# A graph network on one core: the own half of a 25-tile product made at another place for 15 tiles

## The diff under test

Behind the layernorm of groups 0, 1 and 2, TensorE turns h of each tile and makes its own half of hp; ScalarE copies both out of PSUM, and SyncE stores them in memory (`hp_own`, `hp_turned`). `dense(1)` stands behind these products in TensorE's program. In the hp stage SyncE loads both back for tiles 10 to 24; TensorE makes only the neighbour half and the bias there, and VectorE adds the loaded own half in the PSUM bank before ScalarE takes the relu. Tiles 0 to 9 go as before. The rest of the diff renumbers semaphores.

```diff
+        EARLY = [range(T)[some_of(k)] for k in range(TI - 2)]
+        NA = sum(len(tiles) for tiles in EARLY)
+        LOW = min(EARLY[-1])
...
+            def keep_early():
+                for s in range(2):
+                    sp.wait_ge(ab[f"stored{s}"], 16 * STORED[s])
+                for k, tiles in enumerate(EARLY):
+                    for u, t in enumerate(tiles):
+                        a = k * UN + u
+                        sp.wait_ge(L["thp"]["out"], a + 1)
+                        sp.dma_start(hp_own[t], tile_in[:, a % 2, :]).then_inc(ab[f"stored{a % 2}"], 16)
+                        sp.dma_start(hp_turned[t], tile_T[:, a % 2, 0:D]).then_inc(ab[f"stored{a % 2}"], 16)
+            def load_early():
+                for s in range(2):
+                    sp.wait_ge(ab[f"stored{s}"], all_stored(s))
+                for b in range(NB):
+                    sp.wait_ge(ranked[b], 16 * OWN[b])
+                sp.wait_ge(ab["counted"], counted_by(BLOCKS - 1))
+                sp.wait_ge(whole, 2)
+                sp.wait_ge(kept, 16)
+                for t in range(LOW, T):
+                    if t - LOW >= 8:
+                        sp.wait_ge(ds["hp"], 1 + (t - LOW) // 4 * 4 - 4)
+                    s = hp_loaded(t)[0][0]
+                    sp.dma_start(G[:, (t - LOW) % 8, :], hp_own[t]).then_inc(s, 16)
+                    sp.dma_start(H[:, t, 0:D], hp_turned[t]).then_inc(s, 16)
...
                 if n == 0:
+                    keep_early()
                     keep_x()
                     rank_blocks()
+                    load_early()
                     keep_own()
...
+            def early_turned(a):
+                act.wait_ge(L["thp"]["turned"], a + 1)
+                if a >= 2:
+                    act.wait_ge(ab[f"stored{a % 2}"], 16 * (STORED[a % 2] + a // 2 * 2))
+                act.activation(tile_T[:, a % 2, 0:D], ps_T[a % 2][:, 0:D], ACT.Copy).then_inc(L["thp"]["lhs"], 1)
+            def early_own(k):
+                early_turned(k * UN)
+                for a in range(k * UN, (k + 1) * UN):
+                    if a + 1 < (k + 1) * UN:
+                        early_turned(a + 1)
+                    act.wait_ge(L["thp"]["mm"], a + 1)
+                    act.activation(tile_in[:, a % 2, :], ps_o[a % 2][:, :], ACT.Copy).then_inc(L["thp"]["out"], 1)
             root(0)
             for k in range(TI - 2):
                 root(k + 1)
                 rows_h(k)
                 if k:
                     second(k - 1)
+                early_own(k)
...
             def pool_turned(t):
-                act.wait_ge(S["turned"], t + 1)
-                act.activation(H[:, t, :], ps_T[t % 2][:, :], ACT.Copy).then_inc(S["lhs"], 1)
+                act.wait_ge(S["turned"], NA + t + 1)
+                lo = 0 if t < LOW else D
+                act.activation(H[:, t, lo:HID], ps_T[t % 2][:, lo:HID], ACT.Copy).then_inc(S["lhs"], 1)
             def pool_out(t):
-                act.wait_ge(S["mm"], t + 1)
+                if t < LOW:
+                    act.wait_ge(S["mm"], hp_products(t))
+                else:
+                    act.wait_ge(ds["hp"], 1 + t - LOW + 1)
                 act.activation(acc512[:, POOL_AT[t], :], ps_o[t % 4][:, :], ACT.Relu).then_inc(S["out"], 1)
...
-                    for k in range(KH):
+                    for k in range(KH) if t < LOW else range(KD, KH):
                         of = ...
                         mm = pe.transpose(ps_T[s][:, k * P:(k + 1) * P], of, ident[:, :])
...
-                    for k in range(KH):
+                    for k in range(KH) if t < LOW else range(KD, KH):
                         mm = pe.matmul(bank[:, :], H[:, t, k * P:(k + 1) * P], w_hp[:, k, :], start=False, stop=k == KH - 1)
...
+            def early_products(a):
+                S = L["thp"]
+                w(pe, S["out"], a - 1)
+                pe.wait_ge(S["lhs"], a + 1)
+                for c in range(KD):
+                    mm = pe.matmul(ps_o[a % 2][:, :], tile_T[:, a % 2, c * P:(c + 1) * P], w_hp[:, c, :], start=c == 0, stop=c == KD - 1)
+                mm.then_inc(S["mm"], 1)
+            for k in range(len(EARLY)):
+                early_turn(k, 0)
+                for u in range(UN):
+                    if u + 1 < UN:
+                        early_turn(k, u + 1)
+                    early_products(k * UN + u)
+            pe.wait_ge(L["thp"]["out"], NA)
             dense(1)
             pool()
...
+            for t in range(LOW, T):
+                (loaded, base), n = hp_loaded(t)
+                ve.wait_ge(loaded, base + n)
+                ve.wait_ge(L["thp"]["mm"], hp_products(t))
+                ve.tensor_tensor(ps_o[t % 4][:, :], ps_o[t % 4][:, :], G[:, (t - LOW) % 8, :], ALU.add)\
+                    .then_inc(ds["hp"], 1)
```

More of the change, by code:

```diff
@@ L99, in build_gnn @@
         own_rows = dram("own_rows", [T, P, HID])
+        hp_own = dram("hp_own", [T, P, HID])
+        hp_turned = dram("hp_turned", [T, P, D])
         spill = dram("spill", [SPILLS, P, REC], I32)
@@ L314, in some_of, with all_stored, hp_products, hp_loaded @@
             return slice((TI - 1 - k) * UN, (TI - k) * UN)
+        EARLY = [range(T)[some_of(k)] for k in range(TI - 2)]
+        NA = sum(len(tiles) for tiles in EARLY)
+        LOW = min(EARLY[-1])
+        STORED = [(T + 1) // 2, T // 2]
+        KEPT0 = 16 + 16 * 2 * sum(1 for t in range(LOW, T) if (t - LOW) // 4 % 2)
+        OUT0 = 16 * 2 * sum(1 for t in range(LOW, T) if (t - LOW) // 4 % 2 == 0)
+        def all_stored(s):
+            return 16 * (STORED[s] + 2 * len(range(s, NA, 2)))
+        def hp_products(t):
+            return NA + t + 1
+        def hp_loaded(t):
+            c = (t - LOW) // 4
+            return (kept, 16) if c % 2 else (self_out, 0), 16 * 2 * sum(1 for v in range(LOW, T) if (v - LOW) // 4 in range(c % 2, c + 1, 2))
         def sum_bank(j, t):
@@ L370, in build_gnn @@
         srcs = sems("srcs", "in dve")
-        ds = sems("ds", "bias part1 rest part2 part3 used mm out rows sent")
+        ds = sems("ds", "hp part1 rest part2 part3 used mm out rows sent")
         block_in = [sem(f"block_in{b}") for b in range(NB)]
@@ L592, in keep_x @@
                 sp.dma_start(x_kept[:, :], x_flat).then_inc(kept, 16)
+            def keep_early():
[21 more added lines that the diff above has]
+                    sp.dma_start(H[:, t, 0:D], hp_turned[t]).then_inc(s, 16)
             def keep_own():
                 for q in range(DIRECT, T):
-                    sp.wait_ge(L["thp"]["out"], T + q - DIRECT + 1)
+                    sp.wait_ge(L["thp"]["out"], NA + T + q - DIRECT + 1)
                     sp.dma_start(own_rows[q], H[:, tile_at(q), :]).then_inc(self_out, 16)
-                sp.wait_ge(self_out, 16 * (T - DIRECT))
+                sp.wait_ge(self_out, OUT0 + 16 * (T - DIRECT))
             def self_rows(q):
@@ L664, in block_to @@
                 sp.dma_start(to[:, 0:(z - a) * P], adj_ranked[hb][t * P:(t + 1) * P, :]).then_inc(s, 16)
-            sp.wait_ge(kept, 32)
+            sp.wait_ge(kept, KEPT0 + 16)
             block_to(last_block[NB], kept, T - 1, 0)
@@ L689, in _ @@
             block_to(last_block[0], ranked[3], T - 2, 1)
-            sp.wait_ge(kept, 48)
+            sp.wait_ge(kept, KEPT0 + 32)
             block_to(last_block[1], kept, T - 1, 1)
@@ L760, in scatter @@
                 for k, t in enumerate(order):
-                    po.wait_ge(L[ph]["out"], k + 1)
+                    po.wait_ge(L[ph]["out"], (NA if ph == "thp" else 0) + k + 1)
                     po.indirect_dma_start(out=table, out_offset=bass.IndirectOffsetOnAxis(ap=node_of[:, t:t + 1], axis=0),
@@ L1098, in _ @@
             S = L["thp"]
+            for s in range(2):
+                act.wait_ge(ab[f"stored{s}"], all_stored(s))
             spilled(1)
@@ L1103, in pool_in @@
                 folded_in(1, t)
-                w(act, S["turned"], t - 1)
+                if t >= 2:
+                    act.wait_ge(S["turned"], NA + t - 1)
                 act.activation(tile_in[:, t % 2, 0:D], acc256[:, t, :], ACT.Identity, scale=rdeg[:, t:t + 1])\
@@ L1136, in own @@
             def own(q):
-                act.wait_ge(L["thp"]["mm"], T + q - DIRECT + 1)
+                act.wait_ge(L["thp"]["mm"], hp_products(T - 1) + q - DIRECT + 1)
                 act.activation(H[:, tile_at(q), :], ps_o[q % 5][:, :], ACT.Copy).then_inc(L["thp"]["out"], 1)
@@ L1391, in turn_next @@
                     pe.wait_ge(S["in"], t + 1)
-                    w(pe, S["lhs"], t - 1)
-                    for k in range(KH):
+                    if t >= 2:
+                        pe.wait_ge(S["lhs"], NA + t - 1)
+                    for k in range(KH) if t < LOW else range(KD, KH):
                         of = H[:, t, k * P:(k + 1) * P] if k < KD else tile_in[:, s, (k - KD) * P:(k - KD + 1) * P]
@@ L1398, in pool @@
                 turn_next(0)
-                pe.wait_ge(ds["bias"], 1)
+                pe.wait_ge(ds["hp"], 1)
```

(37 more changed lines are left out.)

## What the kernel has to compute

```python
h = relu(layernorm(x))                                   # 3125 x 256
msum = segment_sum(h[src], dst, n)
h1 = h @ W1_self + (msum / clip(deg, 1)) @ W1_neigh + b1  # 3125 x 512
hp = relu(h1 @ W_pool + b_pool)                          # 3125 x 512
hmax = segment_max(hp[src], dst, n)
...
```

## Where the time went without the edit

| what | us |
|---|---|
| median of 3 runs | 2683.89 (2683.45 to 2687.07) |
| profiled execution, its own time | 2678.08 |
| profiled execution, span of the records | 2676.1 |
| TensorE busy over the span | 2031.2 (76%) |
| TensorE busy, 1100 to 1180 us, in each 20 us | 19.95, granted clock 1.00 |
| TensorE busy, 780 to 840 us | 0, granted clock 0.50 |
| fp32 product of 128x512 in the hp stage, x200 | 0.594 each, overlapping |
| VectorE add of 128x512 fp32 from PSUM to SBUF, x181 | 0.684 each |
| a 384 KB block from memory, issue to landing | 3.0 to 4.9 |
| an 800 KB block to memory, issue to landing | 5.5 |
| 1024 KB of rows to memory, issue to landing | 4.0 |
| last scatter of `table_hp` ends | 1188.3 |

### Profiler output for the unedited kernel

One profiled execution on the slowest core, in us unless ns is written; L12 is line 12 of the kernel. 1 busy time (PEld: TensorE's weight loads), 2 busy tenths in 40 slices (PEclk: granted clock), 3 DMA queues, 4 the chain that ended last, 5 costly groups with the idle time before them and its releaser, 6 DMA issues.

```text
span 2676.1 us, 32172 instructions
## 1 busy us (share of the span) xinstructions
PE 2031.2 (76%) x10914; PEld 1301.6 (49%) x10968; DVE 1599.3 (60%) x2947; ACT 555.8 (21%) x1123; POOL 1499.6 (56%) x1487
## 2 busy tenths in 40 slices
PE   7998355546753989897999999978998526576576
PEld 4554244434322878443444444434887315454465
DVE  9595666653355778115588887856022655656664
ACT  2343133321223433321111111111011111111100
POOL 0036777777775333127777777710011777777774
PEclk9999555558876999998999999989999557787788
DMA  4335566674436988127777778733333334444453
GB/s 145 132 143 182 167 169 160 165 190 145 150 109 172 336 286 316 48 95 222 243 245 248 249 245 255 252 88 122 103 122 112 98 105 127 152 153 128 152 151 87
DMA packets 244453, 452.90 MB, mean 169 GB/s; under 512 B 117916, under 2 KB 148132, under 8 KB 237505
## 3 DMA queue, kind: packets, MB, share of 16 engines
q0 software_dynamic: 88016, 283.11, 35.1%
q1 hardware_dynamic: 62510, 109.50, 12.0%
q10 hardware_dynamic: 93764, 58.28, 7.2%
HBM read 357.41 MB, written 93.43 MB: 168 GB/s over the span
## 4 chain that ended last, share of the span: by engine, by line
PE 19%; POOL 14%; DMA 9%; issue 7%; DVE 6%; DVEq 1%; ACT 0%; POOLq 0%; ACTq 0%
POOL G L830 14%; PE ps_o L1460 7%; PE ps_o L1479 5%; DMA G<-table_hp,idx 4%; DMA G<-table,idx 4%; PE ps_T L1479 2%; DVE acc L1850 2%; DVE acc L1844 1%; PE ps_T L1443 1%; PE ps_o L1416 1%; DVE acc L1885 1%; PE ps_o L1594 1%; PE ps_o L1519 1%; DVE H L2268 0%; PE ps_T L1594 0%
## 5 line engine op out<-in xcount | busy, mean ns | idle before, releaser
L830 POOL DMA_INDIRECT G<-table,idx x832 | 840.0, 1010 | 260.5 <-issue 210.8
L1850 DVE TENSOR_TENSOR acc<-acc,G 128x256 f32 (+1 forms) x832 | 465.3, 559 | 337.6 <-DMA G<-table,idx 167.2
L830 POOL DMA_INDIRECT G<-table_hp,idx x416 | 429.8, 1033 | 139.9 <-issue 88.3
L1460 PE MATMUL ps_o<-x,wreg 128*128 128x512 bf16 x1832 | 406.7, 380 | 9.6 <-DVE x L2125 4.0
L1844 DVE SCALAR_TENSOR_TENSOR acc<-G,wt,acc 128x256 f32 x416 | 201.5, 484 | 207.0 <-DMA G<-table,idx 158.9
L1460 PEld LDWEIGHTS ps_o<-x,wreg 128*128 128x128 bf16 x1875 | 183.7, 98 | 237.8 <-issue 17.8
L1479 PE MATMUL ps_o<-acc,G 128*128 128x256 bf16 x1700 | 265.5, 274 | 0.0
L762 POOL DMA_INDIRECT table<-H,node_of x25 | 24.0, 961 | 299.2 <-ACT H L1171 296.5
L1323 PE MATMUL ps_o<-wreg 128*128 128x100 bf16 x588 | 117.8, 370 | 82.0 <-DVE wreg L1961 82.0
L1270 PE MATMUL ps_o<-wreg,tile_T 128*128 128x512 f32 x400 | 177.9, 595 | 1.1 <-DVE wreg L1657 1.1
L1479 PEld LDWEIGHTS ps_o<-acc,G 128*128 128x128 bf16 x1700 | 167.3, 98 | 20.4
(11 more groups left out here) (305 smaller groups left out, 3081.5 us busy)
## 6 DMA issues: line engine op xcount, KB each, us to landing
table<-G ACTq DMA_DIRECT2D x25, 1024.0 KB, 4.0
wreg<-adj_ranked SPq DMA_DIRECT2D x60, 384.0 KB, 4.9
G<-table,idx POOLq DMA_INDIRECT x832, 2.8
G<-adj_ranked SPq DMA_DIRECT2D x28, 384.0 KB, 3.0
adj<-wreg ACTq DMA_DIRECT2D x13, 800.0 KB, 5.5
adj_ranked<-G SPq DMA_DIRECT2D x25, 416.0 KB, 7.6
G<-adj_ranked SPq DMA_DIRECT2D x25, 416.0 KB, 3.1
wreg<-adj_ranked SPq DMA_DIRECT2D x25, 416.0 KB, 5.0
```

The source lines that it names most:

```text
L830: po.indirect_dma_start(out=gathered(width, h, u), out_offset=None, in_=table, in_offset=bass.IndirectOffsetOnAxis(ap=idx[:, kind, r:r + 1 ...
L1460: mm = pe.matmul(sum_bank(j, t)[:, :], piece_of(m, n, z - a)[:, b, (t - a) * P:(t - a + 1) * P], set_part(SETS[j][n - 1 - b], k), start=b ...
L1850: return ve.tensor_tensor(view[:, t, :], view[:, t, :], row, ALU.max if kind == "max" else ALU.add)
```

## Timing with the edit

Run time stayed within half a per cent, down by 0.36%.

The kernel became slightly faster: 2674.10 us in the median of 11 runs (2670.49 to 2682.65) against 2687.07 us of the kernel before (2677.16 to 2691.71, 11 runs). The ratio is 0.9964, with a 95% interval of 0.9952 to 0.9975, so the gain is about 10 us of 2687; the two medians lie 13.0 us apart. The prediction was 2662 us, a gain of 22, and its range ended at 2676; the median lies inside the range, by 2 us.

A forecast was written before the change was run, and what follows sets the result against it. TensorE was taken to set the hp stage's pace, and hp to lie on the path. About 26 us saved there, less 4 us charged for early work, gave 2662 us, a gain of 22; range 2652 to 2676 (8 in 10).

The forecast's parts named there:

- What the change gained in the hp stage: hp stage: 15 of 25 tiles settle at 2.25 us each in place of 4.09, about 26 us net.
- That this lies on the path to the end: Behind hp: the next gather waits for hp's last scatter, so the saving of about 26 us counts.
- What the early products cost in front: End of first gather: last early group ends 0 to 11 us after 845, delaying the adjacency product; charged 4 us.
- its prices: Early tiles, each buffer waiting for its stores: some 4.2 us a tile at half clock, 3.4 at full clock.
- the charge: Before the adjacency product: 4 us set against the saving for the early work ending late.
- The landing of a store at the end of the gather: Early tiles: about 3.5 us assumed for a store, estimated from landing times in the table.
- The warmer clock: Adjacency product: starts later, but on a warmer clock; no separate size given, within the 4 us charged.
- the range's slow side: Whole kernel: the predicted 2662 us could reach 2676 us, the upper end of the 8 in 10 range.
- The strongest rival: Early tiles, named in the experiments: TensorE at half clock sets the pace, about 3.9 us a tile; no chance given.
- The way to the other side: Early groups: slow stores and low clock make each 27 us, ending about 871, eating 26 us: 2690 us; slower 0.06.

## Looking back

### Why the prediction was right about the hp stage and wrong about the cost in front

**What the change gained in the hp stage was forecast rightly.** The prediction let a tile with half the products settle at 2.25 us in place of 4.09, and the stage become 26 us shorter. A tile took 2.27 us, and the stage fell from 108.55 to 82.69 us, by 25.9. That this lies on the path to the end was right too: the rest of the kernel behind it took 1487.3 us before and 1487.8 after, and with the early work left out and the hp stage alone changed, the kernel took 0.9898 of the time before, 27 us less.

**What the early products cost in front was forecast about four times too small, and this is the step that failed.** The prediction put them into 70 us of idle TensorE at the end of the first gather, where they fit if a group of five tiles takes under about 18 us. By its prices of 3.4 us a tile at full clock and 4.2 at half the last group ended 0 to 11 us too late; with a warmer clock in mind it charged 4. The adjacency product started 20.7 us later and the hp stage 19.3 us later. From group 0's rows to that product it took 81.0 us in place of 64.6, 16.4 more; the other 4.3 us are those by which group 0 itself came later in this profiled execution. Three things make up the difference to the charge:

- The landing of a store at the end of the gather. A tile's round is set by its stores: there are two buffers, and a copy waits for the stores of the tile two before it, issued just ahead. ScalarE waited 36.0 us for them in nine waits. The early blocks, each from a group's first copy to its last, took 21.5, 29.0 and 16.9 us, or 4.3, 5.8 and 3.4 us a tile: the first and the third fit the prediction's two prices, the second is 8 us above the higher one. In the median such a store landed in 3.1 us, under the 3.5 that were assumed, but the waits of the second block were 4.4, 5.0 and 8.1 us. The trace of before has a sign of it: a block of the gather's rows took 2.8 us in the median to land when issued from 800 to 815 us, and 6.3 from 828 to 842, with no such store in the kernel.
- What else ScalarE does between the blocks. Rows of h, their bf16 parts and the square roots of a group take 5.0 us (from 810.36 to 815.38, and again from 844.27 to 849.28). The prediction names no term for it; of 20 us between groups, 15 are left for early tiles, not 18. With blocks of 21, 21 and 17 us at its own prices and these 5.0 us between them, the early work would have ended about 8 us after 845 with group 0 on time (an estimate from these rows), twice the charge.
- The warmer clock. The stage of the adjacency took 234.8 us before and 233.4 after, so no more than 1.4 us came back.

From one group's rows to the next it took 25.3, 33.9 and 21.7 us, 81 us in all. Everything behind is in program order: the rows of groups 3 and 4 on ScalarE, which the adjacency's later blocks wait for, and the adjacency product on TensorE. That the median still fell inside the predicted range is owed to the range's slow side, not to a term of the sum.

**The main cause of the small gain, shown:** the waits for the stores of the early tiles push the early block past the end of the gather and give back about 18 of the 27 us that hp saves. With the early products made but not stored, and nothing else changed in front, the early blocks took 12 to 13 us each, the block was over at 839 us, the adjacency product started at 847.0 us (845.5 before), and the kernel took 0.9887 of the time before, against 0.9964 with the stores. That the stores' traffic slows the gather itself, the other way in which they could cost this, doesn't show: from group 0's rows of h to the gather's last addition on VectorE it took 59.0 us with the change (785.20 to 844.20) and 58.7 before (780.90 to 839.57). In the profiled executions hp's 25.9 us less the 16.4 of the longer front leave 9.5 us, about the 10 that the ratio of all runs gives.

**The strongest rival, TensorE's low clock in that stretch, is not the cause.** In the kernel before the engine was idle there at a granted clock of 0.50; with the change it was 0.67 to 0.74 in the windows from 780 to 840 us. Held at 1.00 from 800 to 840 us by added products, the early work took 79.2 us in place of 81.0 and the kernel 0.9955 of the time before: the products came earlier, and ScalarE waited longer for the stores.

**The way to the other side that the prediction named is the one that occurred, in part.** It had stores slow under the gather and a low clock make a group take 27 us, which would end at 2690 us. Counted from one group's rows to the next, the measured groups took 25.3, 33.9 and 21.7 us, 27.0 in the mean; the early blocks alone took 22.5. The stores were the reason and the clock was not, and the rest of that way did not occur: the adjacency product came 20.7 us later instead of 26, and the stage behind it did not get longer (233.4 us for 234.8). The time lies between the forecast and this way.

**What stays open.** How much of the second block's long waits the stores make themselves wasn't separated from what the gather's end does to all transfers: a block of the gather's rows issued from 828 to 842 us took 6.3 us in the median to land before, 6.2 with the early tiles not stored, and 7.5 with the change. Nor was it tried whether more buffers, or the other order of ScalarE's two copies, would bring the full 26 us with the stores kept.

### What to carry to other kernels

Work that is moved into another engine's idle time has to fit the whole round that it goes through there (copy, store, buffer free again), and not only the idle time of the engine that does the products. Count for each group what the engine that copies must also do in the same distance, and take the landing time of a store from a stretch with the same traffic. Where a block overruns by one group, moving fewer tiles costs little: with ten early tiles in place of fifteen, 16.8 of the 25.9 us were kept, at most 1.8 us was paid in front, and the kernel took 0.9947 of the time before (0.9927 to 0.9967), no worse than with fifteen.

### What the runs showed of the hardware that was not expected

The same store of 128 KB from on-chip memory, issued the same way 15 times, landed in 2.0 us at best, 3.1 in the median and 7.6 at worst. Those of the last group, after the gather, held up the next copy for 2.5 us each, those during the gather for 3.4 to 8.1; the longest fell where, in the kernel before, the gather's own rows took 6.3 us in the median to land. The Trainium skill, "DMA: Bandwidth & Descriptors", section "Latency and other measured facts", puts most of a transfer's fixed cost of about 2 us down to the access latency of the memory, 0.2 us in the mean and 2 us at high load. The best case here agrees; 7.6 us is more than the page has for load, and no run here shows how it is made up.

The DMA engines can be busy with little moved: with the change they were busy for 0.76 of the time from 820 to 840 us and moved 132 GB/s; in the kernel before, 0.66 and 79 GB/s there.
